# Attention between two expert layers: stacked q and k transposed by transfers of the SP queue instead of by TensorE, with a new order of TensorE's work

## The diff under test

- `qs` and `ks` are widened to 128 columns per head and padded once by GpSimd: zeros, and for `ks` the ones that used to be loaded into `kT`.
- The turns of q and k on TensorE and their copies on ScalarE are gone. SyncE issues two transposing transfers per tile, one from `qs` to `qT` and one from `ks` to `kT`, each after the previous one of its kind. The writing of the output moves into the same written-out loop of SyncE.
- The four sink keys of a batch are copied by ScalarE to a tile of their own, `kS`.
- TensorE's order in a step changes: the projection moves to the next step, and `values` of the first half come before the sink scores and the turned scores. VectorE's `add` follows, and `vsink` comes after the maxima.
- The small products are spread otherwise: sums, `a_turn` and `a_project` use b4, sinks and turned maxima share b6 on different partitions, `r_turn` uses b7.

```diff
-        qs = sb("qs", [P, TB, H, KR], BF16)
-        ks = sb("ks", [P, TB, KV, KR], BF16)
-        qT = sb("qT", [KR + MR, KV, G, TB, P], BF16)
-        kT = sb("kT", [KR + MR, KV, TB, P], BF16)
+        qs = sb("qs", [P, TB, H, P], BF16)
+        ks = sb("ks", [P, TB, KV, P], BF16)
+        qT = sb("qT", [P, KV, G, TB, P], BF16)
+        kT = sb("kT", [P, KV, TB, P], BF16)
+        kS = sb("kS", [KR, KV, SINKS], BF16)
...
-        b4h = b4[:, :].bitcast(BF16)
-        b6h = b6[:, :].bitcast(BF16)
+        sums_ps, sinks_ps = b4[:, 0:G * P], b6[0:H * SINKS, 0:P]
+        max_rows = b6[KR:KR + MR, 0:P].bitcast(BF16)
...
-            sp.dma_start(kT[KR:KR + MR].rearrange("r k t p -> r k (t p)"), ones_d).then_inc(weights_in, 16)
...
-            for b in range(B):
-
-                sp.wait_ge(x_added, TB * (b + 1))
-                sp.dma_start(out_b[b], xall[:, TB * b:TB * (b + 1), :]).then_inc(out_written, 16)
+            sp.wait_ge(padded, 2)
+
+            def step(b):
+                for t in range(TB):
+                    d = b * TB + t + 2
+                    bd, td = b + (t + 2) // TB, (t + 2) % TB
+                    if has(d, TILES):
+                        wait_apart(sp, a_stacked, bd * 2 + (td // 2 + 1))
+                        if td == 0:
+                            wait_apart(sp, k_sink, bd)
+                        if not isinstance(d, int) or d:
+                            wait_apart(sp, q_in, d * 16)
+
+                        wait_apart(sp, st_ready, (d - 3) * 2)
+                        sp.dma_start_transpose(qT[:, :, :, td, :].rearrange("r k g q -> r (k g) q"), qs[:, td].rearrange("p h c -> p (h c)")).then_inc(q_in, 16)
+                        wait_apart(sp, k_in, d * 16)
+
+                        wait_apart(sp, st_ready, (d - 2) * 2)
+                        sp.dma_start_transpose(kT[:, :, td, :], ks[:, td].rearrange("p h c -> p (h c)")).then_inc(k_in, 16)
+                    if t == 3 and has(b - 1, B):
+                        sp.wait_ge(x_added, b * TB)
+                        sp.dma_start(out_b[bass.ds(b - 1, 1)].rearrange("b p t d -> (b p) t d"), tiles((b - 1) * TB, TB)).then_inc(out_written, 16)
+
+            for b in range(-3, B + 2):
+                step(b)
...
             def scores(n, t):
 
-                pe.wait_ge(k_copied, n + 1)
+                wait_apart(pe, q_in, n * 16 + 16)
+                wait_apart(pe, k_in, n * 16 + 16)
...
-                    if t == 1 and has(b, B):
-                        sink_values(b)
                     if has(c, TILES):
                         scores(c, tc)
-                        if tc:
-                            sink_scores(tc, b)
+                    if has(g, TILES):
+                        project(g, b, t - 3)
                     if has(e, TILES) and te:
                         turn_sinks(te, be, b)
-                    if has(d, TILES):
-                        turn_q(d, td, bd, b, t + 2)
+                    if has(e, TILES):
+                        values(e, te, 0, be)
                     if has(f, TILES):
                         turn_sums(f, b, t - 2)
+                    if has(c, TILES) and tc:
+                        sink_scores(tc, b)
                     if has(k, TILES):
                         turned_scores(k, t, 0, has(c, TILES))
                     if has(e, TILES):
-                        values(e, te, 0, be)
-                    if has(d, TILES):
-                        turn_k(d, td, b, t + 2)
+                        values(e, te, 1, be)
                     if has(k, TILES):
                         turned_scores(k, t, 1, has(c, TILES))
+                    if t == 1 and has(b, B):
+                        sink_values(b)
...
-                    if has(d, TILES):
-                        act.wait_ge(q_turned, d + 1)
-                        nc.scalar.copy(qT[0:KR, :, :, td, :].rearrange("r k g q -> r (k g) q"),
-                                       b4h[0:KR, :].rearrange("r (h q) -> r h q", h=H)).then_inc(q_copied, 1)
...
-                        if h == 0 and has(d, TILES):
-                            act.wait_ge(k_turned, d + 1)
-                            nc.scalar.copy(kT[0:KR, :, td, :], b4h[0:KR, 0:KV * P].rearrange("r (k q) -> r k q", k=KV)).then_inc(k_copied, 1)
+                        if h == 0 and t == 3 and has(b + 1, B):
+                            wait_apart(act, k_in, (b + 1) * (16 * TB) + 16)
+
+                            wait_apart(act, sink_ready, (b + 1) * ST)
+                            nc.scalar.copy(kS[:], kT[0:KR, :, 0, 0:SINKS]).then_inc(k_sink, 1)
...
             def maxima(n, t, b):
 
                 for h in range(2):
+                    if h and has(n - 4, TILES):
+                        add(n - 4)
                     wait_apart(dve, s_ready, n * 2 + h + 1)
...
+            gp.memset(qs[:].rearrange("p t h c -> p (t h c)"), 0.0).then_inc(padded, 1)
+            link(gp.memset(ks[:].rearrange("p t h c -> p (t h c)"), 0.0))
+            for j in range(KV):
+                ins = gp.memset(ks[:, :, j, KR + 3 * j:KR + 3 * j + 3], 1.0)
+            ins.then_inc(padded, 1)
```

More of the change, by code:

```diff
@@ L98, in constants @@
         o += c
-    rows = np.zeros((MR, KV, T), np.float32)
-    for r in range(MR):
-        rows[r, r // 3] = 1.0
     bf16 = mybir.dt.np(BF16)
     return (np.concatenate(list(tabs.values()), 1), at, np.concatenate(list(tabs16.values()), 1).astype(bf16), ath,
-            rows.astype(bf16))
+            )
 class Count:
@@ L151, in macaron @@
 def macaron(nc, x, Wq, Wk, Wv, Wo, head_scales, head_dirs, gate_w, w1, w2, out):
-    cf, at, ch, ath, kr_ones = constants()
+    cf, at, ch, ath = constants()
     cf_d = nc.inline_tensor(cf, "tables")
     ch_d = nc.inline_tensor(ch, "tables16")
-    ones_d = nc.inline_tensor(kr_ones, "max_rows")
-    cf_d, ch_d, ones_d = (a.ap() if hasattr(a, "ap") and callable(a.ap) else a for a in (cf_d, ch_d, ones_d))
+    cf_d, ch_d = (a.ap() if hasattr(a, "ap") and callable(a.ap) else a for a in (cf_d, ch_d))
     slots_d = [nc.dram_tensor(f"slots{i}", (E * CAP, ROW), F32, kind="Internal").ap() for i in range(2)]
@@ L341, in macaron @@
         a_vsink = sem("a_vsink")
[L343 to L346, removed]
+        padded = sem("padded")
+        q_in = sem("q_in")
+        k_in = sem("k_in")
+        k_sink = sem("k_sink")
         v_copied = sem("v_copied")
@@ L367, in macaron @@
         x_added = sem("x_added")
-        N_WEIGHTS = 7
+        N_WEIGHTS = 6
         ST = TB - 1
@@ L530, in _ @@
             bank4, bank5, bank6, bank7 = Bank(), Bank(), Bank(), Bank()
+            bank_sinks, bank_max = Bank(), Bank()
             def warm(n):
@@ L541, in _, with r_turn @@
             turn(b6[:, 0:E], gw[:, :], ident[0:E, 0:E]).then_inc(gw_turned, 1)
-            def r_turn(g, i, g_of):
-                bank4.take(pe, i, r_xnT, lambda i: g_of(i) + 1)
+            def r_turn(g, i, g_of, bank, ps):
+                bank.take(pe, i, r_xnT, lambda i: g_of(i) + 1)
                 for t in range(TB):
                     pe.wait_ge(r_xn, g * TB + (t + 1))
-                    last = turn(b4[:, P * t:P * (t + 1)], xn[:, t, :], ident)
+                    last = turn(ps[:, P * t:P * (t + 1)], xn[:, t, :], ident)
                 last.then_inc(r_turned, 1)
@@ L569, in route_step @@
                 if has(k + 1, B):
-                    r_turn(k + 1, k, lambda i: i + 1)
+                    r_turn(k + 1, k, lambda i: i + 1, bank4, b4)
                 if has(k, B):
@@ L668, in a_turn @@
             def a_turn(bb, b):
-                bank6.take(pe, b, a_xnT, lambda b: b + 4)
+                bank4.take(pe, b, a_xnT, lambda b: b + 4)
                 for t in range(TB):
                     pe.wait_ge(a_xn, bb * TB + (t + 1))
-                    last = turn(b6[:, P * t:P * (t + 1)], an[:, t, :], ident)
+                    last = turn(b4[:, P * t:P * (t + 1)], an[:, t, :], ident)
                 last.then_inc(a_turned, 1)
@@ L676, in a_project @@
                 pe.wait_ge(a_xnT, bb + 1)
-                bank6.take(pe, b, a_qkv_copied, lambda b: (b + 2) * 2 + half + 1)
+                bank4.take(pe, b, a_qkv_copied, lambda b: (b + 2) * 2 + half + 1)
                 for u in range(2):
-                    last = mm(b6[:, 2 * D * u:2 * D * (u + 1)], anT[:, 2 * half + u, :], wqkv[:, :],
+                    last = mm(b4[:, 2 * D * u:2 * D * (u + 1)], anT[:, 2 * half + u, :], wqkv[:, :],
                               start=(u == 0), stop=(u == 1), skip_group_check=True)
                 last.then_inc(a_qkv, 1)
[L683 to L694, removed]
             def scores(n, t):
-                pe.wait_ge(k_copied, n + 1)
+                wait_apart(pe, q_in, n * 16 + 16)
+                wait_apart(pe, k_in, n * 16 + 16)
                 lo = 0 if t else P
@@ L712, in sink_scores @@
             def sink_scores(t, b):
+                if t == 1:
+                    pe.wait_ge(k_sink, b + 1)
```

(80 more changed lines are left out.)

## The program it belongs to

```python
def reference(x, Wq, Wk, Wv, Wo, head_scales, head_dirs, gate_w, w1, w2):
    x = x + 0.5 * ffn(layernorm(x), gate_w, w1, w2)     # top-1 routing, 16 experts, capacity 320
    x = x + attn(layernorm(x), Wq, Wk, Wv, Wo, head_scales, head_dirs)
    x = x + 0.5 * ffn(layernorm(x), gate_w, w1, w2)
    return x

def attn(x, Wq, Wk, Wv, Wo, head_scales, head_dirs):    # 8 heads, 4 kv heads, head size 16
    q, k, v = heads(x @ Wq), heads(x @ Wk), heads(x @ Wv)
    q, k = rope(q), rope(k)
    k, v = repeat(k, 2), repeat(v, 2)
    scores = einsum('bhtd,bhsd->bhts', q, k) * 0.25
    qp = einsum('bhtd,hd->bht', q[..., :3], head_dirs)
    kp = einsum('bhsd,hd->bhs', k[..., :3], head_dirs)
    scores = scores + head_scales[:, None, None] * (qp[..., :, None] * kp[..., None, :])
    allowed = (j <= i) & ((j < 4) | (j >= i - 127))     # window of 128 keys and 4 sinks
    p = softmax(where(allowed, scores, -inf))
    return merge(einsum('bhts,bhsd->bhtd', p, v)) @ Wo
```

## Baseline

| | |
|---|---|
| median of 3 runs | 598.34 us (596.28 to 598.92) |
| profiled execution: own time | 597.75 us |
| profiled execution: span | 596.0 us |
| PE busy | 478.4 us (80%) |
| DVE busy | 347.1 us (58%) |
| ACT busy | 315.0 us (53%) |
| POOL busy | 221.9 us (37%) |
| mean granted clock of TensorE | 0.943 of full speed |
| clears of the slots, SP queue | 16 of 330 KB, 4.8 us each from issue to landing |

### Its profile

One profiled execution on the slowest core, in us unless ns is written; L12 is line 12 of the kernel. 1 busy time (PEld: TensorE's weight loads), 2 busy tenths in 40 slices (PEclk: granted clock), 3 DMA queues, 4 the chain that ended last, 5 costly groups with the idle time before them and its releaser, 6 DMA issues.

```text
span 596.0 us, 11004 instructions
## 1 busy us (share of the span) xinstructions
PE 478.4 (80%) x3083; PEld 313.4 (53%) x3083; DVE 347.1 (58%) x1826; ACT 315.0 (53%) x624; POOL 221.9 (37%) x266
## 2 busy tenths in 40 slices
PE   4445399999465789989898999999999935999991
PEld 3333166666223545555565665655565523766670
DVE  5655124333229778879979798888867442333420
ACT  5345053434234477686777868677676531443440
POOL 2767303535734050410515235161122332053555
PEclk9999999999877699999999999999899967999996
DMA  8831235454436000000000000000001012455540
GB/s 292 253 116 48 63 108 165 150 168 125 128 91 233 4 2 1 19 1 2 19 8 22 15 22 13 10 25 10 28 10 33 17 33 64 140 152 161 152 122 34
DMA packets 44697, 45.59 MB, mean 77 GB/s; under 512 B 4919, under 2 KB 34000, under 8 KB 44616
## 3 DMA queue, kind: packets, MB, share of 16 engines
q1 hardware_dynamic: 40040, 36.79, 20.3%
q0 software_dynamic: 4608, 8.22, 4.0%
HBM read 29.27 MB, written 19.17 MB: 81 GB/s over the span
## 4 chain that ended last, share of the span: by engine, by line
PE 42%; DVE 28%; issue 11%; POOL 6%; ACT 5%; DMA 4%; SPq 1%; another core or an unknown queue 1%; POOLq 0%; DVEq 0%; ACTq 0%
DVE junk L1197 11%; PE sc L599 10%; PE b L609 6%; PE b L588 4%; PE b L768 3%; PE sc L707 2%; POOL slots L1352 2%; DMA slots<-pay,slot_i 2%; PE sc L536 2%; PE b L679 2%; POOL out L1372 2%; POOL x L1372 2%; ACT qT L1005 2%; PE b L623 1%; PE b L776 1%
## 5 line engine op out<-in xcount | busy, mean ns | idle before, releaser
L1197 DVE CUSTOM_DVE_ANT_0 junk<-sc,cht 128x256 bf16<-128x256 f32 (+1 forms) x256 | 82.2, 387 | 8.3 <-PE sc L707 6.8
L911 ACT ACTIVATE hT<-sc 128x320 f32<-128x320 f32 x128 | 55.9, 437 | 48.3 <-PE sc L599 36.2
L1352 POOL DMA_INDIRECT slots<-pay,slot_i x64 | 63.5, 992 | 48.2 <-issue 22.2
L599 PE MATMUL sc<-enT,w1s 128*128 128x320 f32 x256 | 74.8, 436 | 0.8 <-DVE enT L1160 0.4
L1397 POOL COPY vaug<-vall 128x64 f32<-128x64 f32 x32 | 8.7, 277 | 176.6 <-PE b L776 112.6
L609 PE MATMUL b<-hT,w2s 128*128 128x320 f32 x256 | 73.8, 432 | 0.0
L768 PE MATMUL b<-probs,vaug 128*32 128x256 f32 x448 | 61.2, 388 | 0.0
L1372 POOL DMA_INDIRECT out<-yrow,ytok x40 | 38.9, 972 | 57.2 <-DVE yrow L1170 46.3
L1372 POOL DMA_INDIRECT x<-yrow,ytok x40 | 38.9, 972 | 57.2 <-DVE yrow L1170 46.2
L975 ACT ACTIVATE probs<-sc 128x1024 f32<-128x1024 f32 x48 | 49.1, 1023 | 18.8 <-PE sc L736 18.6
L599 PEld LDWEIGHTS sc<-enT,w1s 128*128 128x128 f32 x256 | 47.5, 190 | 21.2 <-issue 3.2
(11 more groups left out here) (146 smaller groups left out, 956.5 us busy)
## 6 DMA issues: line engine op xcount, KB each, us to landing
w1s<-in_L_ffn_w SPq DMA_DIRECT2D x32, 256.0 KB
w2s<-in_L_ffn_w SPq DMA_DIRECT2D x32, 256.0 KB
slots<-fresh SPq DMA_DIRECT2D x16, 330.0 KB, 4.8
rows<-slots SPq DMA_DIRECT2D x16, 330.0 KB
xall<-in_L_attn_x SPq DMA_DIRECT2D x8, 256.0 KB
xall<-x SPq DMA_DIRECT2D x8, 256.0 KB, 2.7
out<-xall SPq DMA_DIRECT2D x8, 256.0 KB
slots<-pay,slot_i POOLq DMA_INDIRECT x64
```

The costliest lines, as they stand in the source:

```text
L599: mm(hid[f], w1s[a][:, P * f:P * (f + 1)], enT[:, :, HALF * a:HALF * (a + 1)], start=True, stop=True).then_inc(e_hid, 1)
L911: nc.scalar.activation(hT[a][:, f, :], hid[f], ACT.Gelu_apprx_tanh).then_inc(e_gelu, 1)
L1197: ins = v.tensor_tensor_reduce(junk[:, H // 2 * h + i, lo:], sc[h][:, i // G, 2 * P * (i % G) + lo:2 * P * (i % G + 1)], tab16["window"][: ...
L1352: gp.indirect_dma_start(out=slots_d[phase], out_offset=bass.IndirectOffsetOnAxis(ap=slot_i[s][:, t:t + 1], axis=0), in_=pay[s][:, t, :], i ...
```

## Forecast, written ahead of the run

VectorE was to replace TensorE as the bound in steady attention, at 31.1 us of work in a 32.6 us batch. The sum was 598.3 - 24 (batches, ramp and drain) + 9 (start and memsets) = 583 us, range 568 to 604.

## Timing with the edit

New time over old: 1.0313, so slower.

The changed kernel takes 618.95 us (median of 10 runs, 612.01 to 621.50), against 598.27 us before: a ratio of 1.0313, 95% interval 1.027 to 1.0356. It is slower by 3.1%.

A forecast was written before the change was run, and what follows sets the result against it.

The forecast's parts named there:

- The step that failed: Steady attention: products with probabilities fill TensorE while VectorE takes the maxima, so the new order helps; no separate size given.
- the size of the gain in a steady batch: Steady attention: a batch of four tiles falls from 35.70 to 32.6 us, a gain of 3.1; seven batches give 22 us.
- The start: SP queue: first transposing transfers issue behind eight slot clears and drain behind 2.6 MB, making the start 8 us late.
- The larger memsets of GpSimd: Start of the kernel: the larger memsets cost 0 to 3 us, taken as 1.
- The rival: Transposing transfers: a pair needing 11 us would pace the 32 tiles, ending near 675 us; chance of slower overall 0.19.

## Afterwards

### Why the prediction was wrong

The forecast was a gain of 15 us, to 583 us in a range of 568 to 604. The kernel took 618.95 us, 20.7 more than the 598.27 before.

**The main cause: the early products with values.** The change puts the first half of `values` ahead of the turned scores. It then waits for ScalarE's copy of the previous sums out of the same bank, which comes late in ScalarE's queue, and the in-order TensorE waits with all that stands behind. The idle time ahead of the weight loads of these products rose from 7.3 to 63.9 us, and that of their matmuls from 0 to 22.0 us. With both halves of `values` alone moved back the kernel took 595.19 us instead of 618.95. In the traces this gave 276.3 - 258.3 = 18.0 us between the first and the last scores and 145.5 - 138.5 = 7.0 us behind them. The wait and the clock share this: with useless matmuls in the gap the granted clock of a batch went from 0.95 to 1.00, the batch from 37.5 to 36.1 us and the stretch between the first and the last scores from 276.3 to 265.8 us, 10.5 of the 18.0. How the 18 us divide exactly was not measured, nor was one half of the products moved without the other; the gap in the trace stands ahead of the first.

**The step that failed** first is the claim that the new order helps, because products with values fill TensorE while VectorE takes the maxima. It looked at which engine has room, not at what the products wait for: when ScalarE's copy `ou` ends depends on its place in ScalarE's queue, not on how busy ScalarE is. The granted clock was tacitly taken as 1.00 in all cases, too. The batch was forecast at 32.6 us and took 37.5, with 6.4 us of idle TensorE instead of about 4 and TensorE busy for 31.1 us instead of 28.7 at a clock of 0.95.

**A second step failed, the size of the gain in a steady batch.** Taking the twelve transposes of a tile off TensorE was to bring a batch from 35.7 to 32.6 us, with TensorE busy for 28.7 us and VectorE, at 31.1 us of work, setting the pace with 1.5 us of gaps. The shortest steady batch of any of these kernels took 34.8 us. With `values` moved back and the rest kept, three steady batches in a row took 34.8, 35.8 and 36.8 us at clocks of 1.00, 0.95 and 0.91, 35.8 us on average. Even at full clock TensorE was busy for 29.9 us, and VectorE, with 31.2 us of work, had 3.6 us of gaps. The gain that this kernel did have over the one before came in the batches at either end of attention, which hold less work; the one behind the three took 32.1 us against 34.1 before. With the whole old order of TensorE's and VectorE's work and the transposing transfers kept, the stretch between first and last scores was 269.5 us against 269.1 before: taking 1.03 us of TensorE's work per tile away brought nothing there. What TensorE no longer did it spent waiting: for the maxima 13.3 us between 240 and 440 us instead of 1.6 in the old order, and with only `values` moved back for VectorE's addition, in stretches of up to 2.8 us. Behind such a stretch the clock fell to 0.51 in a window of 2 us. That these waits and the clock explain the whole of the missing gain was not tested. The moved projection and sinks, with VectorE's order that belongs to them, are worth 605.6 - 595.2 = 10.4 us once `values` is back in its old place, so part of the new order does help.

**The start was sized rightly.** The first scores were expected 8 us late, behind the clears in the SP queue; they came 7.6 us late, at 196.16 instead of 188.56. The clears delay the issue: from the issue of the first transfer of k to the first scores it took 2.8 us (193.28 to 196.1) behind the clears and 3.3 us (186.67 to 190.0) with the clears moved, so a wait for their 2.6 MB to drain, which the forecast also named, is not seen. With the clears moved behind the first transfers the kernel took 612.02 us, 6.9 less. The larger memsets of GpSimd, put at 1 us, cost nothing to be seen: the reload of `x` starts at 165.4 us before and 165.0 after.

**The rival did not come about.** It held that the transposing transfers might need 11 us per tile and pace the kernel. They are issued in 1.25 and 1.19 us, q's lands in 3.1, and after the first tile the scores wait for none. The loss came by a way that the prediction had not named.

The balance of the two traces: 7.5 us at the start, 25.0 from the place of `values`, and -10.8 from all the rest (269.1 us between first and last scores before, 258.3 with `values` moved back) make 21.7 of the 21.9 us between the spans. With both losses removed the ratio to before was 0.9775 (0.9701 to 0.9848), so the transposing transfers with the rest of the change do bring 2.2%, between 1.5 and 3.0.

### What to carry to other kernels

Before moving work forward on an in-order engine, find what releases its buffer and where the releaser stands in its own engine's queue; a copy at the end of a lightly loaded queue is still late. A product that fills a gap well in one place blocks everything behind it in another. Put the first small transfer on which a stage waits ahead of bulk transfers of the same queue that nobody needs yet, and after taking work off TensorE look at what it waits for in its place and at its granted clock, batch by batch. Cut batches for such a comparison at an event that comes once in each, and compare a batch with its own counterpart: the last ones hold less work.

### What the runs showed of the hardware

- A transposing transfer from SBUF to SBUF of 256 KB takes 1.25 us to issue and lands in 3.1 us, against 0.36 and 2.7 us for an ordinary load of that size.
- In a stretch in which TensorE was busy for 31.1 of 37.5 us, one gap of 1.9 us was followed by nearly 4 us at mostly 1.2 GHz (granted clock 0.60 and 0.55); TensorE had been busy for 2.1 of the 4 us before. With the products with values moved back, the same followed a gap of 2.8 us (0.64 and 0.51). In the changed kernel with its order as it was, ten small matmuls per tile in those gaps kept the granted clock at 1.00 and shortened the batch by 1.4 us, though they compute nothing.
